# Twelve layer-norm tiles and the router's small loads in the second attention's tail, gelu in four pieces, and the clearing of the table of places in the first attention's tail

### What is the reference?

```python
x = x + L0_xattn(layernorm(x), ctx)      # 8 batches of 256, 16 heads of 16, with Wo
x = x + L0_ffn(layernorm(x))             # 8 experts, inner 256, the 2 best of each token
x = x + L1_xattn(layernorm(x), ctx)      # no output projection
x = x + L1_ffn(layernorm(x))             # 8 experts, inner 672, 1 to 6 of each token

# L1_ffn: how many experts a token takes comes from a small "actor" network
probs = softmax(h @ router_w.T)
a_h = gelu(h @ actor_w1.T + actor_b1)                       # 50 wide
sampled_k = argmax(clip(a_h @ actor_w2.T + actor_b2, -30, 30)) + 1
rank = argsort(argsort(-probs))
scores = where(rank < sampled_k, probs, 0)
for e in range(8):
    out += scores[:, e] * ((silu(h @ gate_w[e].T) * (h @ up_w[e].T)) @ down_w[e].T)
```

### What does the change do?

The clearing of `placed` and the load of layer 0's router weights are issued at the end of the sync queue's work in `a0attend`, and are gone from `a0out` and `m0route`. In `a1attend`, VectorE takes the statistics of 14 tiles between its other work, and normalises 12 of them, with the inverse root by an integer first guess and four Newton steps on VectorE in place of ScalarE's square root; the second layer's small loads are issued there too. `m1route` normalises the 4 tiles that are left. There, gelu is done in four pieces, three of them before the last `hidden` copy, and half of the first expert's weight splitting is moved behind the ranking.

```diff
+    def inverse_roots(self, dve, chain, tiles):
+        ...
+        dve.wait_ge(self.aggr, tiles.stop)
+        do(dve.tensor_scalar(ve, self.mv[:, tiles, 1], EPS, None, ALU.add))
+        do(dve.tensor_scalar(bits, ve.bitcast(I32), 1, None, ALU.arith_shift_right))
+        do(dve.tensor_copy(z, bits))
+        do(dve.tensor_scalar(y.bitcast(I32), z, -1.0, float(0x5f3759df), ALU.mult, ALU.add))
+        for _ in range(4):
+            do(dve.tensor_tensor(z, y, y, ALU.mult))
+            do(dve.tensor_tensor(z, z, ve, ALU.mult))
+            do(dve.tensor_scalar(z, z, -0.5, 1.5, ALU.mult, ALU.add))
+            do(dve.tensor_tensor(y, z, y, ALU.mult))
 def attend(...):                                  # sync queue, after its last loads
+                if clear is not None:
+                    placed, zeros, zeroed, cleared, rw, source, rw_in = clear
+                    sp.dma_start(rw[:], source.rearrange("(c p) n -> p c n", p=P)).then_inc(rw_in, 16)
+                    sp.wait_ge(zeroed, 1)
+                    for n in range(0, PLACES, PLACES // 2):
+                        sp.dma_start(placed[n:n + PLACES // 2].rearrange("n p d -> p n d"),
+                                     zeros[:].to_broadcast([P, PLACES // 2, D])).then_inc(cleared, 16)
+                if small is not None:
+                    small.load(sp)
...
                 for n in range(SLOTS + LEAD + 8):  # VectorE
+                    if ahead is not None:
+                        if n == SLOTS + 2:
+                            moments(range(0, 10))
+                        if n == SLOTS + 5:
+                            moments(range(10, EARLY))
+                            ahead[0].inverse_roots(dve, Chain(dve, inverting), range(0, EARLY))
+                            ahead[0].scale(dve, x_sb, ahead[1], range(0, EARLY))
+                        if n == SLOTS + LEAD:
+                            moments(range(EARLY, EARLY + 2))
 def route(...):                                   # ScalarE
-                norm.root(act, 0)
...
-                        if g + 1 < GROUPS:
-                            norm.root(act, g + 1)
...
-                    if g >= 1:
-                        for c in range(weights.NC)[2 * g - 2:2 * g if g < GROUPS else weights.NC]:
-                            weights.high(act, 0, c)
+                    if 1 <= g < GROUPS:
+                        weights.high(act, 0, g - 1)
+                    if g == GROUPS - 1:
+                        act.wait_ge(w_in, 64)
+                        for q in range(GROUPS - 1):
+                            gelu(q)
+                gelu(GROUPS - 1)
                 act.wait_ge(to_exp, 1)
                 act.activation(V[:], V[:], ACT.Exp).then_inc(from_exp, 1)
-                act.wait_ge(w_in, 64)
-                act.activation(at[:], hidden[0:A], ACT.Gelu_apprx_tanh, bias=b1[:, 0:1]).then_inc(a_act, 1)
+                for c in range(GROUPS - 1, weights.NC):
+                    weights.high(act, 0, c)
...                                                # VectorE
-                for g in range(GROUPS):
-                    norm.statistics(dve, x_sb, g)
-                    for t in range(NT)[g * NT // GROUPS:(g + 1) * NT // GROUPS]:
-                        dve.tensor_scalar(xn[:, t, :], ...).then_inc(xn_made, 1)
-                for c in range(weights.NC):
+                norm.moments(dve, x_sb, range(EARLY + 2, NT))
+                norm.inverse_roots(dve, chain, range(EARLY, NT))
+                norm.scale(dve, x_sb, xn, range(EARLY, NT))
+                for c in range(GROUPS - 1):
                     weights.low(dve, 0, c)
...
                 do(dve.tensor_reduce(rank[:], ahead[:], AXX, ALU.add))
+                for c in range(GROUPS - 1, weights.NC):
+                    weights.low(dve, 0, c)
                 dve.wait_ge(a2_mm, 1)
```

More of the change, by code:

```diff
@@ L32 @@
 LEAD_HEADS = 2 * LEAD + 1
+EARLY = 12
 class Mem:
@@ L97, with __init__ @@
 class Norm:
-    def __init__(self, m):
+    def __init__(self, m, later=None):
+        self.bits = m.sb("bits", [P, NT], I32) if later else None
         self.st = m.sb("st", [P, NT, 6])
@@ L108, in __init__, with signals, moments, do @@
         self.shift = m.sb("shift", [P, NT])
-        self.stats, self.aggr, self.steps, self.rooted = (m.sem(n) for n in ("stats", "aggr", "steps", "rooted"))
+        if later is None:
+            self.stats, self.aggr, self.steps, self.rooted = (m.sem(n) for n in ("stats", "aggr", "steps", "rooted"))
+    def signals(self, m):
+        self.stats, self.aggr, self.xn_made = (m.sem(n) for n in ("stats", "aggr", "xn_made"))
+    def moments(self, dve, x_sb, tiles):
+        for t in tiles:
+            dve.bn_stats(self.st[:, t, :], x_sb[:, t, :]).then_inc(self.stats, 1)
+        dve.wait_ge(self.stats, tiles.stop)
+        for t in tiles:
+            dve.bn_aggr(self.mv[:, t, :], self.st[:, t, :]).then_inc(self.aggr, 1)
+    def inverse_roots(self, dve, chain, tiles):
+        tiles = slice(tiles.start, tiles.stop)
+        ve, y, z, bits = self.ve[:, tiles], self.rstd[:, tiles], self.z[:, tiles], self.bits[:, tiles]
+        def do(ins):
+            chain.step(ins)
+            chain.wait()
+        dve.wait_ge(self.aggr, tiles.stop)
[8 more added lines that the diff above has]
+            do(dve.tensor_tensor(y, z, y, ALU.mult))
+    def scale(self, dve, x_sb, xn, tiles):
+        for t in tiles:
+            dve.tensor_scalar(xn[:, t, :], x_sb[:, t, :], self.mv[:, t, 0:1], self.rstd[:, t:t + 1],
+                              ALU.subtract, ALU.mult).then_inc(self.xn_made, 1)
     def statistics(self, dve, x_sb, g):
@@ L751, in store, with attend @@
             sp.dma_start(self.parts[2 + part][b].rearrange("j r s -> r j s"), tile[:].bitcast(F32)).then_inc(self.k_stored, 16)
-def attend(nc, tag, x_sb, ctx_sb, va, ident, operands, bias=None):
+def attend(nc, tag, x_sb, ctx_sb, va, ident, operands, bias=None, ahead=None, small=None, clear=None):
     SLOTS = B * NP
@@ L775, in attend @@
         oT_mm, recip, normed = m.sem("oT_mm"), m.sem("recip"), m.sem("normed")
-        bias_in, added = m.sem("bias_in"), m.sem("added")
+        bias_in, added, inverting = m.sem("bias_in"), m.sem("added"), m.sem("inverting")
         bias_sb = m.sb("bias", [P, D]) if bias is not None else None
@@ L798, in _ @@
                         operands.load(sp, b + 3)
+                if clear is not None:
[7 more added lines that the diff above has]
+                    small.load(sp)
             @block.gpsimd
             def _(pool):
+                if clear is not None:
+                    pool.memset(clear[1][:], 0.0).then_inc(clear[2], 1)
                 if bias is not None:
@@ L807, in _ @@
                     pool.tensor_tensor(x_sb[:, k, :], x_sb[:, k, :],
-                                       ctx_sb[:, k, :] if bias is None else bias_sb[:], ALU.add)
+                                       ctx_sb[:, k, :] if bias is None else bias_sb[:], ALU.add).then_inc(added, 1)
             @block.tensor
@@ L889, in _, with moments @@
             def _(dve):
+                def moments(tiles):
+                    dve.wait_ge(added, tiles.stop)
+                    ahead[0].moments(dve, x_sb, tiles)
                 for n in range(SLOTS + LEAD + 8):
+                    if ahead is not None:
[7 more added lines that the diff above has]
+                            moments(range(EARLY, EARLY + 2))
                     if n < SLOTS:
@@ L956, in pe_order, with project_out @@
     return order
-def project_out(nc, tag, x_sb, ctx_sb, ident, w, clear):
-    placed, zeros, zeroed, cleared = clear
+def project_out(nc, tag, x_sb, ctx_sb, ident, w):
     with Mem(nc, tag) as m:
@@ L970, in project_out @@
         with nc.Block() as block:
[L971 to L980, removed]
             @block.tensor
@@ L1045, in __init__, with signals, load, route @@
         self.pairs = m.sb("pairs", [P, 3, NE], I32)
-def route(nc, tag, x_sb, ident, tables, weights, rows, acc, router, actor):
-    A = actor["w1n"]
+class Small:
+    def __init__(self, m, router, actor):
+        self.router, self.actor = router, actor
+        self.rw = m.sb("rw", [P, FC, 64 + NE])
+        self.b1 = m.sb("b1", [A1, 1])
+        self.b2 = m.sb("b2", [P, AK])
+        self.w2 = m.sb("w2", [A1, AK])
+    def signals(self, m):
+        self.w_in = m.sem("w_in")
+    def load(self, sp):
+        sp.dma_start(self.rw[:], self.router.rearrange("(c p) n -> p c n", p=P)).then_inc(self.w_in, 16)
+        sp.dma_start(self.b1[:], self.actor["b1"].unsqueeze(1)).then_inc(self.w_in, 16)
+        sp.dma_start(self.b2[:], self.actor["b2"].partition_broadcast(P)).then_inc(self.w_in, 16)
+        sp.dma_start(self.w2[:], self.actor["w2"]).then_inc(self.w_in, 16)
+def route(nc, tag, x_sb, ident, tables, weights, rows, acc, small, norm, xn):
+    A = A1
     R = 64 + NE
@@ L1054, in route @@
     with Mem(nc, tag) as m:
-        norm = Norm(m)
-        xn = m.sb("xn", [P, NT, D])
```

(66 more changed lines are left out.)

### What does the profiler show before the change?

One profiled execution on the slowest core, in us unless ns is written; L12 is line 12 of the kernel. 1 busy time (PEld: TensorE's weight loads), 2 busy tenths in 40 slices (PEclk: granted clock), 3 DMA queues, 4 the chain that ended last, 5 costly groups with the idle time before them and its releaser, 6 DMA issues. The chain is left out here.

```text
span 1056.0 us, 20985 instructions
## 1 busy us (share of the span) xinstructions
PE 844.6 (80%) x7026; PEld 737.6 (70%) x7026; DVE 680.4 (64%) x1659; ACT 507.6 (48%) x1153; POOL 301.4 (29%) x347
## 2 busy tenths in 40 slices
PE   5879998773989982347999753299999999999994
PEld 5766664672888882346665433299999999999994
DVE  7778992666667661667898186565765656656552
ACT  4515777241445441331677654164554555545542
POOL 4240000101434333710011100124444444444443
PEclk9977999855899997565899975599999999999998
DMA  8845620950344443582552082032433434422323
GB/s 258 230 143 121 124 62 2 301 173 16 106 159 150 156 122 101 140 214 76 117 127 58 2 256 77 14 108 52 117 81 86 98 70 121 118 45 41 45 42 40
DMA packets 81316, 115.28 MB, mean 109 GB/s; under 512 B 12312, under 2 KB 69272, under 8 KB 78744
## 3 DMA queue, kind: packets, MB, share of 16 engines
q1 hardware_dynamic: 66584, 88.92, 29.2%
q0 software_dynamic: 14656, 25.43, 12.4%
HBM read 68.36 MB, written 40.83 MB: 103 GB/s over the span
## 5 line engine op out<-in xcount | busy, mean ns | idle before, releaser
L208 PE MATMUL m1experts_pg<-m1experts_xh,m_gh 128*128 128x256 f32 x616 | 176.2, 286 | 7.7 <-DVE m1experts_xl L1938 4.2
L209 PE MATMUL m1experts_pg<-m1experts_xh,m_gl 128*128 128x256 f32 x616 | 174.4, 283 | 0.0
L210 PE MATMUL m1experts_pg<-m1experts_xl,m_gh 128*128 128x256 f32 x616 | 174.4, 283 | 0.0
L1739 POOL DMA_INDIRECT out<-m1experts_ys,m1experts_sidx x56 | 91.1, 1627 | 122.5 <-DMA out<-m1experts_ys,m1experts_sidx 93.5
L208 PEld LDWEIGHTS m1experts_pg<-m1experts_xh,m_gh 128*128 128x128 f32 x616 | 117.0, 190 | 11.4 <-DVE m1experts_xl L1938 6.4
L209 PEld LDWEIGHTS m1experts_pg<-m1experts_xh,m_gl 128*128 128x128 f32 x616 | 117.0, 190 | 0.0
L210 PEld LDWEIGHTS m1experts_pg<-m1experts_xl,m_gh 128*128 128x128 f32 x616 | 116.9, 190 | 0.0
L1888 ACT ACTIVATE m1experts_sg<-m1experts_pg 128x256 f32<-128x256 f32 x140 | 53.4, 381 | 87.6 <-PE m1experts_pg L210 76.4
L1951 DVE TENSOR_TENSOR m1experts_hl<-m1experts_hf,m1experts_hh 128x256 fp32r<-128x256 f32 x140 | 59.4, 424 | 50.8 <-ACT m1experts_hh L1895 50.8
L927 ACT ACTIVATE a0attend_pT<-a0attend_sT 128x512 f32<-128x512 f32 x128 | 68.6, 604 | 42.1 <-PE a0attend_sT L843 42.0
L927 ACT ACTIVATE a1attend_pT<-a1attend_sT 128x512 f32<-128x512 f32 x128 | 68.4, 604 | 40.8 <-PE a1attend_sT L843 40.7
(11 more groups left out here) (346 smaller groups left out, 2310.5 us busy)
## 6 DMA issues: line engine op xcount, KB each, us to landing
m_graw<-in_gu SPq DMA_DIRECT2D x8, 1344.0 KB, 6.2
placed<-all_zeros SPq DMA_DIRECT2D x2, 3968.0 KB, 20.1
placed<-m0experts_ys SPq DMA_DIRECT2D x20, 256.0 KB, 2.5
m_draw<-in_dn SPq DMA_DIRECT2D x8, 640.0 KB, 7.9
m_graw<-in_gu SPq DMA_DIRECT2D x8, 512.0 KB, 3.7
a1heads_ks<-kh SPq DMA_DIRECT2D x32, 128.0 KB, 4.4
a0heads_qs<-qh SPq DMA_DIRECT2D x24, 128.0 KB, 3.5
a0heads_ks<-kh SPq DMA_DIRECT2D x24, 128.0 KB, 4.2
```

What stands on the lines that cost most here:

```text
L208: pe.matmul(out, lh, rh, start=start and a == 0, stop=False)
L209: pe.matmul(out, ll, rh, start=False, stop=False)
L210: last = pe.matmul(out, lh, rl, start=False, stop=stop and a == n - 1)
L1739: pool.indirect_dma_start(out=acc[t % len(acc)], out_offset=bass.IndirectOffsetOnAxis(ap=sidx[:, t:t + 1], axis=0), in_=ys[:, t, :], in_of ...
```

### How long did it take before?

| what | value |
|---|---|
| median of 3 runs | 1060.24 us |
| profiled execution, its span | 1058.63, 1056.0 |
| busy: TensorE, VectorE, ScalarE, GpSimd | 844.6, 680.4, 507.6, 301.4 |
| the two stores that clear `placed` | issued from 187.10 in `a0out`, median 20.1 to landing |
| load of layer 0's router weights (`rw`) | issued at 206.60 in `m0route` |
| `m0route` to the first instructions of the experts | 206.6 to 254.5 |
| VectorE idle in `a1attend` after the last maxima | 3.79 before 585.85, 9.31 before 597.34, 4.34 before 603.87 |
| `m1route` to the experts' first product | 607.2 to 681.95 |
| granted TensorE clock, 610 to 620, 620 to 630, 640 to 680 | 0.51, 1.00, 0.50 of full speed |
| last piece of the chain of waits ahead of the experts' products | table from VectorE, then gather, product at 681.95 |

### What happened to the run time?

New time over old: 0.9916, so faster.

The changed kernel took 1053.42 us, the median of 11 runs (1044.48 to 1058.70), against 1060.85 us for the kernel before in 11 runs beside it. The ratio is 0.9916 with a 95% interval of 0.989 to 0.9941: 6 to 12 us faster, within the range that was forecast.

A forecast was written before the change was run, and what follows sets the result against it. The prediction took both route stages, where the change acts, as chains not bound by one engine. Gains of 3 and 9.7 us less 1.2 lost gave 11.5 us, so 1048.7 us, range 1043 to 1054.

The forecast's parts named there:

- 9.7 in the second: Second route: the step after the 6.24 us wait, before 644.18, comes near 634.5, a gain of 9.7 us.
- Gelu's products under the ranking: Second route: gelu's products, 6.99 us, lie under softmax and ranking; the 6.24 us wait goes, 2.6 us of splitting comes ahead.
- The last logits near 626 us: Second route: with four tiles left to normalise, TensorE begins near 607.2, and the last logits come near 626 instead of 632.7.
- 3.01 us for a set of four router products at the low clock: Second route: TensorE's own work sets the pace, 1.94 and 3.01 us a group at the low clock, less at the high.
- The wait for layer 0's router weights: First route: with the clearing done in the attention's tail, TensorE starts about 2.9 us earlier, and 3 us last.
- VectorE's groups of four tiles would come at TensorE's pace: First route: VectorE's groups follow the pace of TensorE's tiles, so 3 us of the earlier start were expected to last.
- The tail of the second attention: Second attention's tail: VectorE's added work slightly overfills its 3.79 and 9.31 us; TensorE waits, losing about 1.2 us.

### Why was the prediction right in its range and off in two terms?

The forecast was 1048.7 us (1043 to 1054), 11.5 us of gain from three terms: 3 us in the first route, 9.7 in the second, less 1.2 in the second attention's tail. Measured were 1053.42 us and a ratio of 0.9916, faster by 6 to 12 us. By the medians the gain is 7.4 us, two thirds of the forecast, and the time lies 0.6 us below the upper end of the range. The way and the main cause were right; that the number fell inside the range is in part luck.

The main cause of the outcome is the second route, the chain from the last context tile to the second experts' first product. It took 76.3 us before and 69.0 and 70.7 in two profiles of the changed kernel. Two things shorten it: VectorE has 12 of the 16 tiles normalised before the stage begins, which is worth 3.8 us (72.5 us with it alone), and gelu's products lie under the ranking, worth 1.8 to 3.5 us together with the moved weight splitting (the first expert's weights are split into a high part by ScalarE and a low part by VectorE). With all that the change does in layer 1, and the clearing and the router's load of layer 0 left in their old places, the kernel took 1056.03 us, ratio 0.9935 (0.9905 to 0.9964).

**Gelu's products under the ranking: right.** Before the change VectorE waited 6.24 us for the products that follow gelu, ahead of adding the actor's bias to them. The forecast had that wait vanish, with 2.6 us of weight splitting put in its place, and so this piece 3.0 us shorter. From logits to mask the route took 14.5 us before and 11.1 and 11.7 after. With gelu in one piece behind the exponential again, and the splitting in its old places, it took 14.5 us, the wait was 6.24 us again, and the kernel 1058.84 us, ratio 0.996.

**The last logits near 626 us: wrong, and this is the step that mis-sized the largest term.** That was 6.7 us earlier than before; measured were 2.9 to 4.0 us (25.9 us from the last context tile before, 22.0 and 23.1 after). The forecast counted TensorE's products and ScalarE's copies and took it that nothing else stood ahead of the copies. But ScalarE works in order, and the first piece of weight splitting stands ahead of the third group's copies. Normalisation became faster than the load of those weights, which starts only with the stage and was there 9.4 and 10.1 us after its issue, so ScalarE waited 3.3 and 3.9 us for it. Before the change ScalarE came to that splitting 12 us after the issue and did not wait. With the splitting one group later there was no such wait, the logits came after 17.7 us, the route took 65.6 us and the kernel 1050.22, ratio 0.9886 (0.9824 to 0.9948). By the traces this is the cause; the times of the two kernels can't be told apart.

The forecast also took 3.01 us for a set of four router products at the low clock. The clock rose during that set: sets that ran at 0.50 throughout took 3.66 us.

A second hold is on the same engine: the table load of 1.28 us and three gelu pieces of together 1.95 us stand ahead of the last copy of hidden values. In the changed kernel's first profile TensorE waited 2.56 us for that copy. With gelu in one piece again the wait was 0.68 us, but there more splitting stood ahead of the third group's copies and TensorE waited 5.08 us there in place of 2.86, so that the logits came after 22.1 us, no earlier. No run took this hold away by itself.

The page "ScalarE: Activation LUTs" of the Trainium skill, under "What ACT_TABLE_LOAD costs", gives 1283 ns for such a load and about 1380 ns more for a drain with it. The 1.28 us agree. The drain does not show here: in the changed kernel's second profile the load begins at 625.00, 0.02 us after the instruction before it, and the first gelu at 626.30.

**The wait for layer 0's router weights: right in kind, half in size.** The forecast had TensorE start 2.9 us earlier and keep 3 us. With only that load moved, TensorE started at 210.40 in place of 213.36, but the first route got 1.4 us shorter, 47.5 us in place of 48.9. The step that failed is that VectorE's groups of four tiles would come at TensorE's pace. They come at their own, 4.7 us apart, and set the pace. The late TensorE had held them once only: ScalarE's square root for the second group stood behind its first copy for TensorE, and VectorE waited 1.64 us for that root; with the load moved it waited 0.27, and the difference is the 1.4 us. In a profile with the load in its old place and the layer 1 changes made, that wait was 2.64 us and the route took 49.8. The effect on the time is too small to be measured: 0.9991 (0.9958 to 1.0024). That the clearing stores are what held this load is argued: it took 6.7 us to land behind them, while TensorE had a small load of the second route, with no stores ahead of it, 2.7 us after its issue.

**The tail of the second attention: a little less than feared.** 24.8 us in both profiles against 24.0, where 1.2 us of loss was forecast. VectorE's new work overran TensorE's transposes twice: TensorE waited 0.54 and 0.97 us for VectorE there, in place of 0.37 and 0.38.

**Not forecast: 1 us in the second experts.** From their first product to the last output it took 361.5 to 361.8 us in the five profiles that have the changes in layer 1, and 360.5 to 360.7 in the three without them. Half of it to all of it is lost at the start of the stage: the first output tile comes 17.9 to 18.4 us after the first product in the five and 17.4 in the three. It goes with the granted clock, which 4 to 8 us after the first product is 0.50 to 0.60 of full speed in the five and 0.74 to 0.77 in the three, so TensorE gets its full clock later there; why is open.

**Not forecast: the tail of the first attention.** In four of the five profiles with the clearing stores beside it, it took 30.4 to 30.6 us, and 24.0 in the fifth; without them 24.0, 24.0 and 24.8. The 6.5 us go with the granted clock, 0.50 instead of 1.00. The stores do not force it: the changed kernel's second profile kept the full clock through 345 GB/s of them. Nor are they needed for it: in one profile of eight the second attention's tail, with no stores beside it, took 30.6 us. If the stores cost 6.5 us in most executions and the kernel before had no such falls, the kernel with only the clearing and the load moved would be slower than before, and it is not (0.997, 0.994 to 1.0001). Whether the stores make the fall likelier stays open: four of five tails with them against one of eleven without is few, but not even.

By stages the changed kernel gains 1.4 and 5.7 to 7.4 us in the routes and loses 0.8 and 1.0, some 5.3 to 7.0 us in all. The medians differ by 7.4. Against the forecast 11.5, the first route is short by 1.6, the second by 2.3 to 4.0, and the experts take 1.0 away, while the tail cost 0.4 less than was put down for it.

### What carries over to other kernels?

When a stage is sped up, look in each in-order engine's program for work that waits on a load issued at the stage's start: slack that hid the load before is gone, and here moving such work one group back shortened the chain by 3.4 to 5.1 us. When a late engine starts sooner, ask which engine sets the pace behind it: here a start 3 us earlier was worth 1.4, the time for which it had held the engine that did. Lay independent products, as those of gelu, under another engine's chain (1.8 to 3.5 us here), but count the table load and the pieces that must run ahead of the copy the chain waits for. Where the profiled executions of one kernel spread by 1%, compare stages between named instructions and not the spans.

### What did the runs show of the hardware?

The granted TensorE clock fell to half in the middle of a steady attention tail, with TensorE busy 3.56 of 4 us in the window before, and stayed there to the tail's end, about 19 us later; in another execution of the same kernel it did not. That alone moves an execution by 6.5 us, about as much as all that this change does in layer 1 (ratio 0.9935). In the same kernel the range of times was 1044.48 to 1058.70 us, with mean clocks from 0.883 to 0.865.
